# Attention on one core: left slots first with waits of their own, and the 384-wide pieces weighed in float32

**Profiler page.** How to read it: one execution, slowest core, us unless ns; L and a number is a source line. 1 busy time by engine, 2 the same in 40 slices (tenths; PEclk the granted TensorE clock), 3 DMA queues, 4 the chain that set the end, 5 groups by cost and what they waited for, 6 DMA issues and landing times. The chain is left out here.

```text
span 5066.7 us, 84689 instructions
## 1 busy us (share of the span) xinstructions
PE 3697.3 (73%) x28907; PEld 2605.5 (51%) x28907; DVE 3704.5 (73%) x4463; ACT 2570.4 (51%) x4134; POOL 2389.1 (47%) x1532
## 2 busy tenths in 40 slices
PE   2997645555555569948936998999989898994595
PEld 1663224444434446637813665666656565663484
DVE  6993579999999989930067888888888888885101
ACT  1222456666666632222214676777767676784221
POOL 0220268888888832220034666656656666600202
PEclk9998767777777789959958999999999999996697
DMA  2000001001101000024532222222222222202254
GB/s 86 0 0 4 7 21 32 30 29 30 31 29 29 30 28 0 0 96 153 162 118 55 55 54 48 47 49 68 52 64 53 52 53 54 52 10 91 73 181 155
DMA packets 236314, 276.23 MB, mean 55 GB/s; under 512 B 63820, under 2 KB 183557, under 8 KB 234561
## 3 DMA queue, kind: packets, MB, share of 16 engines
q1 hardware_dynamic: 223056, 244.85, 17.8%
q0 software_dynamic: 8704, 24.35, 1.4%
q10 hardware_dynamic: 4224, 2.76, 0.2%
HBM read 152.60 MB, written 36.04 MB: 37 GB/s over the span
## 5 line engine op out<-in xcount | busy, mean ns | idle before, releaser
L2247 DVE TENSOR_TENSOR att_b_prob_low<-att_b_prob,att_b_prob_high 128x1024 f16<-128x1024 f32 (+2 forms) x640 | 780.4, 1220 | 64.0 <-ACT att_b_prob_high L2214 55.2
L2274 DVE TENSOR_REDUCE att_b_neg_max<-att_b_peek 128x1 f32<-128x1024 f32 (+1 forms) x748 | 667.8, 906 | 143.1 <-PE att_b_peek L2102 115.8
L2212 ACT ACTIVATE att_b_prob<-att_b_score,att_soft 128x1024 f32<-128x1024 f32 (+2 forms) x640 | 633.7, 990 | 219.9 <-PE att_b_score L2125 145.7
L1030 PE MATMUL mix_scan_hT<-ident,mix_scan_h 128*128 128x128 f32 x1024 | 248.7, 389 | 536.1 <-DVE mix_scan_h L978 502.1
L2214 ACT ACTIVATE att_b_prob_high<-att_b_score,att_soft 128x1024 f16<-128x1024 f32 (+2 forms) x640 | 630.8, 986 | 10.1 <-PE att_b_o L2153 3.6
L1030 PEld LDWEIGHTS mix_scan_hT<-ident,mix_scan_h 128*128 128x128 f32 x1024 | 172.5, 197 | 650.7 <-DVE mix_scan_h L978 443.9
L2149 PE MATMUL att_b_o<-att_b_vh,att_b_prob_high 128*128 128x65 f16 x4352 | 464.4, 195 | 36.9 <-DVE att_b_prob_low L2247 27.5
L2123 PE MATMUL att_b_score<-att_b_q_both,att_b_k_twice 128*128 128x512 f16 (+3 forms) x1280 | 450.5, 352 | 31.4 <-ACT att_b_prob_high L2214 21.9
L2149 PEld LDWEIGHTS att_b_o<-att_b_vh,att_b_prob_high 128*128 128x128 f16 x4352 | 402.4, 98 | 128.8 <-DVE att_b_prob_low L2247 73.5
L2153 PE MATMUL att_b_o<-att_b_vh,att_b_prob_low 128*128 128x65 f16 x4352 | 463.2, 194 | 0.0
L2151 PE MATMUL att_b_o<-att_b_vl,att_b_prob_high 128*128 128x64 f16 x4352 | 462.7, 193 | 0.0
(11 more groups left out here) (344 smaller groups left out, 9612.7 us busy)
## 6 DMA issues: line engine op xcount, KB each, us to landing
moe_w<-in_L_ffn_W_dram SPq DMA_DIRECT2D x64, 1024.0 KB, 8.1
mix_scan_b_row<-mix_b_rows SPq DMA_DIRECT2D x128, 256.0 KB, 3.2
att_b_crossed<-att_b_raw SPq DMA_DIRECT2D x512, 64.0 KB, 2.0
att_b_q_both<-att_b_halves SPq DMA_DIRECT2D x240, 64.0 KB, 2.0
att_b_k_twice<-att_b_halves SPq DMA_DIRECT2D x240, 64.0 KB, 2.0
moe_slots_in<-moe_route_zero SPq DMA_DIRECT2D x2, 4096.0 KB, 14.6
moe_exp_x<-moe_slots_in SPq DMA_DIRECT2D x32, 256.0 KB, 4.5
moe_slots_out<-moe_exp_y POOLq DMA_DIRECT2D x32, 256.0 KB, 6.5
```

The source lines that it names most:

```text
L1030: last = pe.transpose(hT_ps[:, j * D + m * P:j * D + (m + 1) * P], hs[:, b * W + m * GRP + t * P:b * W + m * GRP + (t + 1) * P], ident[:, :])
L2212: act.activation(prob[:, at:at + width], score[m % 2][:, 0:width], ACT.Exp, scale=soft[:, 0:1])
L2247: dve.tensor_tensor(prob_low[:, at:at + width], prob[:, at:at + width], prob_high[:, at:at + width], ALU.subtract).then_inc(low_ready, 1)
L2274: last = dve.tensor_reduce(neg_max[:, first + col:first + col + 1], peek_bank(kind, s)[:, base:base + nb * P], AX.X, ALU.max, negate=True)
```

**Starting point.**

| | before |
|---|---|
| time, median of 3 runs | 5061.44 us |
| profiled execution | 5068.41 us, span 5066.7 us |
| busy over the span | TensorE 73%, VectorE 73%, ScalarE 51%, GpSimd 47% |
| busy in 3000 to 3400 us, inside attention | TensorE 353.88, VectorE 337.48, ScalarE 274.98, GpSimd 255.30 of 400 us |
| granted TensorE clock, 3000 to 3400 us | 0.96 |
| granted clock, 3350 to 3364, 3364 to 3370, 3370 to 3385 us | 1.00, 0.86, 0.83 |

**Reference program.**

```python
q, k, v = split(x @ W_qkv)            # 16 heads of 64
q, k = apply_rope(q), apply_rope(k)
dots = einsum('bhid,bhjd->bhij', q, k) * 64 ** -0.5
attn = softmax(where(causal, -max, dots), axis=-1)
out = einsum('bhij,bhjd->bhid', attn, v)
out = layernorm(relu(out @ W_o1) @ W_o2) * gamma
```

**Change tried.** It has two parts. First, the order of the peek slots: the left ones of all late query tiles come before all right ones, and the one wait of a slot on queries and keys of its own group becomes two, each for the last 512 tokens that the slot reads (the queries of its tile, the keys up to its last block). Second, the last piece of each query group, which is 384 wide and holds three blocks, is weighed in float32: one exponential, no low part, one float32 product for each block in place of three in float16, against a float32 copy of the values that ScalarE makes beside the float16 one. The float32 probabilities have four buffers instead of two. Their room, with that of the transposed heads, is lent by the first 5120 columns of X, which are stored to DRAM as the attention begins and fetched after the heads.

```diff
+            lent = nc.dram_tensor(f"{name}_lent", (P, BORROWED), F32, kind="Internal").ap()
+            attention_heads(nc, X, ident, dram, rope, xh, xl, unit, per_unit, soft, acc, x_parked, acc_parked, lent,
+                            name + "_b")
...
+        attention_out(nc, X, ident, dram, acc, 1, f"{name}_out1", ((earlier[:, :], acc_parked), (X[:, 0:BORROWED], lent)), fetched)
+        attention_out(nc, X, ident, dram, earlier, 0, f"{name}_out0", (), fetched)
...
-    for i in range(SB, SB + GT, 2):
-        slots += [[left(i)], [left(i + 1)], [right(i, 0), right(i + 1, GRP)]]
-    for i in range(SB + GT, QT):
-        slots += [[left(i)], [right(i, 0)]]
-    return slots
+    slots += [[left(i)] for i in range(SB, QT)]
+    slots += [[right(i, 0), right(i + 1, GRP)] for i in range(SB, SB + GT, 2)]
+    return slots + [[right(i, 0)] for i in range(SB + GT, QT)]
+
+
+def chunks_needed():
+
+    queries, keys = [0], [0]
+    for slot in slots_of_head():
+        queries.append(max(queries[-1], max(i // GT + 1 for i, *_ in slot)))
+        keys.append(max(keys[-1], max((first + nb - 1) // GT + 1 for _, _, _, first, nb, _ in slot)))
+    return queries, keys
...
+WHOLE = [PIECES_S[n][1][0][0] == PIECES_S[n][0] * GT + 2 for n in range(NH)]
+SPLITS = [m for m in range(STEPS) if not WHOLE[m % NH]]
...
+PROBS = 4
+BORROWED = PROBS * SPAN + 2 * GRP
...
+        v = sb("v", [P, 2 * QT * 2 * COL])
+        v_whole = v[:, :].rearrange("p (s e) -> p s e", e=COL)
         v_cols = vh[:, :].rearrange("p (s e) -> p s e", e=COL)
-        prob = sb("prob", [P, 2 * SPAN])
+        prob, headsT = X[:, 0:PROBS * SPAN], X[:, PROBS * SPAN:BORROWED]
...
+        def split(t, m):
+
+            return t * len(SPLITS) + sum(1 for u in SPLITS if u < m) - sum(1 for u in SPLITS if u >= m + STEPS)
...
+                    sp.dma_start(lent, X[:, 0:BORROWED]).then_inc(x_lent, 16)
...
+            pool.memset(v_whole[:, :, ONE:ONE + 1], 1.0).then_inc(masks, 1)
...
-                top = max(i for i, *_ in SLOTS[n])
-                if h == 0 and (n == 0 or top // GT > max(i for i, *_ in SLOTS[n - 1]) // GT):
-                    pe.wait_ge(stacked[0], q_count(p, top // GT + 1))
-                    pe.wait_ge(stacked[1], k_count(p, top // GT + 1))
+                if h == 0 and Q_CHUNKS[n + 1] > Q_CHUNKS[n]:
+                    pe.wait_ge(stacked[0], q_count(p, Q_CHUNKS[n + 1]))
+                if h == 0 and K_CHUNKS[n + 1] > K_CHUNKS[n]:
+                    pe.wait_ge(stacked[1], k_count(p, K_CHUNKS[n + 1]))
...
-                pe.wait_ge(low_ready, piece(t, m + 1))
+                if WHOLE[n]:
+                    pe.wait_ge(expd, piece(t, m + 1))
+                else:
+                    pe.wait_ge(low_ready, split(t, m + 1))
...
+                    whole = slice(m % PROBS * SPAN + at, m % PROBS * SPAN + at + P)
                     at = slice(m % 2 * SPAN + at, m % 2 * SPAN + at + P)
                     s = b * QT * 2 + k * 2 + h
                     first, final = opens and (k, i) == (blocks[0][0], blocks[0][2]), ends and k == Q * GT + i
                     out, out_v = o_cols[:, i, :], o_cols[:, i, 0:HEAD]
+                    if WHOLE[n]:
+                        last = pe.matmul(out, prob[:, whole], v_whole[:, s, 0:HEAD + 1], start=first, stop=final,
+                                         skip_group_check=True)
+                        continue
...
+                if kind == FIRST:
+                    act.wait_ge(x_lent, 16)
...
+                    act.copy(v_whole[:, at:at + GT * 2, 0:HEAD], side_ps[:, :].rearrange("p (s d) -> p s d", d=HEAD))
...
-                at, width = m % 2 * SPAN, width_of(m)
+                to, at, width = m % PROBS * SPAN, m % 2 * SPAN, width_of(m)
                 act.wait_ge(scored, piece(t, m + 1))
-                wait_unless_first(act, low_ready, piece(t, m - 1))
-                act.activation(prob[:, at:at + width], score[m % 2][:, 0:width], ACT.Exp, scale=soft[:, 0:1])
+                if WHOLE[(m - PROBS) % NH]:
+                    wait_unless_first(act, p_done, piece(t, m - PROBS + 1))
+                else:
+                    wait_unless_first(act, low_ready, split(t, m - PROBS + 1))
+                ins = act.activation(prob[:, to:to + width], score[m % 2][:, 0:width], ACT.Exp, scale=soft[:, 0:1])
+                if WHOLE[m % NH]:
+                    ins.then_inc(expd, 1)
+                    return
...
-                    if has_piece(kind, v - 1):
+                    if has_piece(kind, v - 1) and not WHOLE[(v - 1) % NH]:
...
-            if fetch:
-                sp.dma_start(fetch[0][:, :], fetch[1]).then_inc(fetch[2], 16)
+            for to, parked in fetch:
+                sp.dma_start(to, parked).then_inc(fetched, 16)
 
         @block.scalar
         def _(act):
-            if fetched is not None:
-                act.wait_ge(fetched, 16)
+            if not fetch:
+                act.wait_ge(fetched, 2 * 16)
...
+            dve.wait_ge(fetched, 2 * 16)
```

More of the change, by code:

```diff
@@ L1520, in experts_and_attention, with attention_outputs @@
             acc = inner.enter_context(nc.sbuf_tensor(f"{name}_acc", [P, QT * D], F32))
-            attention_heads(nc, ident, dram, rope, xh, xl, unit, per_unit, soft, acc, x_parked, acc_parked, name + "_b")
-            attention_outputs(nc, X, ident, dram, acc, acc_parked, name)
-def attention_outputs(nc, X, ident, dram, acc, acc_parked, name):
+            lent = nc.dram_tensor(f"{name}_lent", (P, BORROWED), F32, kind="Internal").ap()
+            attention_heads(nc, X, ident, dram, rope, xh, xl, unit, per_unit, soft, acc, x_parked, acc_parked, lent,
+                            name + "_b")
+            attention_outputs(nc, X, ident, dram, acc, acc_parked, lent, name)
+def attention_outputs(nc, X, ident, dram, acc, acc_parked, lent, name):
     with ExitStack() as ctx:
@@ L1529, in attention_outputs @@
         fetched = nc.alloc_semaphore(name=f"{name}_fetched")
-        attention_out(nc, X, ident, dram, acc, 1, f"{name}_out1", (earlier, acc_parked, fetched))
-        attention_out(nc, X, ident, dram, earlier, 0, f"{name}_out0", None, fetched)
+        attention_out(nc, X, ident, dram, acc, 1, f"{name}_out1", ((earlier[:, :], acc_parked), (X[:, 0:BORROWED], lent)), fetched)
+        attention_out(nc, X, ident, dram, earlier, 0, f"{name}_out0", (), fetched)
 def combine_for_attention(nc, X, ident, dram, xh, xl, unit, per_unit, soft, x_parked, wide, weight, get, slots_out, name):
@@ L1724 @@
 SLOTS, PIECES_S = slots_of_head(), pieces_of_head()
+Q_CHUNKS, K_CHUNKS = chunks_needed()
 NH = len(PIECES_S)
@@ L1792, in in_turns, with attention_heads @@
     turn(STREAM, 0, AFTER, PAIRS)
-def attention_heads(nc, ident, dram, rope, xh, xl, unit, per_unit, soft, acc, x_parked, acc_parked, name):
+PROBS = 4
+BORROWED = PROBS * SPAN + 2 * GRP
+def attention_heads(nc, X, ident, dram, rope, xh, xl, unit, per_unit, soft, acc, x_parked, acc_parked, lent, name):
     with ExitStack() as ctx:
@@ L1826, in attention_heads @@
         inv = sb("inv", [P, GT])
-        heads, headsT = sb("heads", [P, QT * PAIR]), sb("headsT", [P, 2 * GRP])
+        heads = sb("heads", [P, QT * PAIR])
         score = [ps("score0", SPAN), ps("score1", SPAN)]
@@ L1834, in attention_heads @@
                                           for n in ("crossed_over", "stacked", "shifted"))
-        w_loaded, tables, x_loaded, acc_stored, acc_cleared, wo_loaded, masks, unit_rows, w_step, w_split, qk_projected, raw_ready, rope_step, roped, v_projected, v_high, \
+        w_loaded, tables, x_lent, x_loaded, acc_stored, acc_cleared, wo_loaded, masks, unit_rows, w_step, w_split, qk_projected, raw_ready, rope_step, roped, v_projected, v_high, \
             v_ready, peeked, maxed, min_ready, min_turned, row_ready, scored, expd, low_ready, p_done, \
             inv_ready, o_taken, h_turned, hT_ready, o_ready, added = map(sem, (
-                "w_loaded", "tables", "x_loaded", "acc_stored", "acc_cleared", "wo_loaded", "masks", "unit_rows", "w_step", "w_split", "qk_projected", "raw_ready", "rope_step",
+                "w_loaded", "tables", "x_lent", "x_loaded", "acc_stored", "acc_cleared", "wo_loaded", "masks", "unit_rows", "w_step", "w_split", "qk_projected", "raw_ready", "rope_step",
                 "roped", "v_projected", "v_high", "v_ready", "peeked", "maxed", "min_ready", "min_turned", "row_ready",
@@ L1842, in attention_heads @@
         block = ctx.enter_context(nc.Block())
-        MASKS, Q_STACKS, K_STACKS, CROSSINGS = 6, 4, 6, 4
+        MASKS, Q_STACKS, K_STACKS, CROSSINGS = 7, 4, 6, 4
         qk_count = lambda p, i: p * QK_JOBS + i
@@ L1969, in _ @@
             pool.memset(v_cols[:, :, ONE:ONE + 1], 1.0).then_inc(masks, 1)
-            pool.wait_ge(masks, 4)
+            pool.memset(v_whole[:, :, ONE:ONE + 1], 1.0).then_inc(masks, 1)
+            pool.wait_ge(masks, 5)
             pool.affine_select(out=mask16[:, :], in_=mask16[:, :], compare_op=ALU.is_ge, fill=MASKED, base=0,
```

(6 more changed lines are left out.)

**After the run.** Change in run time: -1.5%.

The kernel takes 4983.62 us (median of four runs, 4975.41 to 4988.62) against 5061.77 us before (median of four runs), a ratio of 0.9847 (95% interval 0.9834 to 0.9860), or 78 us less. The stages ahead of the attention are the same in all kernels and still differ between profiles, so that the attention begins anywhere from 2605 to 2617 us. The attention is therefore also measured by itself, from the first transfer of its weights to the first Relu behind the heads: 1949.3 us before (2616.4 to 4565.7), 1867.1 us after (2612.4 to 4479.5), 82 us less.

A forecast was written before the change was run, and what follows sets the result against it. TensorE and VectorE, in lockstep, were both taken as close to the limit. Hole -72, clock -20, float32 +72, VectorE -40 and lent columns +4 gave about -56 us: 5005 us, between 4955 and 5050.

The forecast's parts named there:

- the hole before the peeks: Before the first left slot of query group 2 each turn: TensorE's 5.4 us wait goes, -72 us in all.
- The clock: After the hole the granted clock is 0.83 for 15 us; without the hole another 15 to 30 return, -20 us.
- The float32 piece, as a cost: In the 384 blocks of the short pieces: float32 products add 60 to 85 us of TensorE, +72 us.
- The float32 piece, as a saving: In the short pieces: VectorE drops 128 subtractions, 109 us; 30 to 45 us less waiting for it, -40 us.
- Lending the columns: Storing and fetching the lent columns, once: 0 to 8 us, +4 us in the sum.
- its sentence on the other side: GpSimd sets the pace, the hole moves to queries of group 3, float32 paid in full: near 5120 us; slower 0.09.

**Why the prediction came out as it did.**

The prediction was 5005 us, between 4955 and 5050, with a chance of 0.86 for faster; the kernel took 4983.62 us, 78 us less than the 5061.77 before. The direction, the range and the main mechanism held. Two terms of the sum did not, the cost and the saving of the float32 piece, and that they had opposite signs was luck.

**The main cause: the hole before the peeks.** TensorE made the peek products ahead of time, and one slot in each turn waited 5.4 us for queries and keys of its own 512 tokens, while it read only older keys. With left slots first and one wait for queries and one for keys, those 5.4 us are gone: the slot starts without a wait, and the idle time before the peek products fell from 118 to 30 us. The kernel before with only this part of the change took 4975.3 us, the whole gain. Both halves are needed. With the separate waits alone, in the old order, it took 5015.6 us, since the keys are then needed two slots later and still come up to 3.2 us late. With the new order and the joint wait it took 5135.7 us, with a hole of 5.4 us and a second one of 3.4 to 5.4 us in nearly every turn. The prediction counted 72 us for the hole; with the order and waits alone the idle time before the peek products was 76 us less.

**The clock.** It was said that the granted clock falls behind the hole and that another 20 us return. In the half turns that hold the place of the hole the mean clock went from 0.93 to 0.98. With the order and waits alone the same 21024 products of the attention kept TensorE busy 1665.2 instead of 1696.2 us, 31 us less, at a clock of 0.97 instead of 0.94 over the attention. But TensorE's idle time in all fell by 59 us only, and not by the 76 that are gone from before the peek products. So hole and clock together gave 90 us in that profile, where 92 were counted, and 14 us of them stay for the clock if the hole is credited with 76. That the 31 us are the clock's alone wasn't isolated.

**The float32 piece, as a cost.** This step failed. TensorE and VectorE were taken to run in lockstep, both close to the limit (88% and 84% busy), so that TensorE's extra work would be paid. It was priced at +72 us: 384 blocks, each two records of 0.12 us instead of three float16 products in 0.09 us. The size was off, since a block took 0.207 us, which makes 44 us. And the term was not to be paid at all: the changed kernel with three float16 products in the place of each float32 one, the low part of these pieces left out and the buffers and waits kept, took 4984.5 us, the same as 4983.6. TensorE then had 28 us less of busy time in the attention (1700.7 to 1672.6) and stood idle 28 us longer before its scores, weighings and peeks. The float32 load of the stationary operand is the longer one, 191 ns for a record against 98 in float16. The Trainium skill, in "TensorE: Matmul & The Clock Gate", section "Weight-path perf modes — Fast Weight Load (FWL) and DoubleRow", says that the fast load is taken with 128 weights and an input type other than FP32; the two durations agree with that rule.

**The float32 piece, as a saving.** This step failed too, in the same way. VectorE loses 128 subtractions, 109 us, and 40 us of less waiting were booked. With these subtractions left out and float16 products throughout, the kernel took 4984.5 us, no less than the 4975.3 with all of them. With the float32 piece alone it took 5061.4 us, a ratio of 1.0003 (0.9993 to 1.0012), so cost and saving come to zero there; on top of the new order and waits they come to 4983.6 against 4975.3 us, a difference within the spread of the runs. The two wrong terms left +32 us in the sum, more than the 21 us by which 5005 lay above 4983.6.

**Why neither is paid.** In the first half of a turn, from the first projection to the eighth, neither TensorE nor VectorE sets the pace, but GpSimd, which rotates the projected queries and keys. This half measures 57.4 to 58.3 us in seven of the eight kernels that were run, whatever TensorE and VectorE have to do in it. In every turn from the second on, in all eight, ScalarE's eighth copy of a projection starts 0.08 to 0.10 us after GpSimd has ended its sixth rotation, and the half lasts as long as the first six rotations and 5.0 to 5.2 us more. That holds for the one exception, too. With the float32 piece alone the half was 56.4 us, as the six rotations took 51.5 us instead of the 53.2 before. The timeline of GpSimd after the change (start us, us, engine, line), at the beginning and the end of six rotations in a row:

```profile
3274.72 1.43 POOL L1895 TENSOR_TENSOR att_b_raw<-att_b_raw,att_b_cos 128x512 f32<-128x512 f32 x1 [27.90 <-DMA att_b_crossed<-att_b_raw]
...
3325.68 1.15 POOL L1902 TENSOR_TENSOR att_b_halves<-att_b_raw,att_b_halves 128x512 f16<-128x512 f32 x1
3326.80 1.26 POOL L1895 TENSOR_TENSOR att_b_raw<-att_b_raw,att_b_cos 128x512 f32<-128x512 f32 x1
```

That is 52.1 us for six rotations, 8.7 us each, without a gap longer than 0.3 us (1.4 us is the longest in any turn of this profile). ScalarE waits for them before it copies the next projection, and the exponentials behind that copy wait with it:

```profile
3322.69 0.58 ACT L2251 ACTIVATE X<-att_b_score,att_soft 128x384 f32<-128x384 f32 x1
3326.93 0.59 ACT L2225 COPY att_b_raw<-att_b_side 128x512 f32<-128x512 f32 x1 [3.65 <-POOL att_b_halves L1902]
```

TensorE's busy share would not have told this: after the change it is busy 54.5 of the 57.7 us of this half, and with float16 products in the place of the float32 ones, 1.2 us less, while the half lasts 57.5 us. In the second half TensorE is busy 50.2 of 53.6 us on the mean. There float16 products take 0.6 us of busy time away, and the half lasts 53.8 us; so TensorE alone is not shown to be the limit there, and why this part of the cost isn't paid stays open. With the float32 piece alone, where the hole is still in it, the second half was 59.8 us against 58.5 before, which takes back what the shorter rotations gave. That GpSimd sets the pace of the first half is read from these rows and from the lengths; a kernel with less work on GpSimd wasn't run. The prediction had named GpSimd in its sentence on the other side, as what would move the hole to the queries of group 3 and give 5120 us. That GpSimd sets the pace is true of half a turn; the rest did not happen. Those queries land in time (the peek products wait 0.2 us for queries in the whole attention), and about the place of the hole the longest idle time is 0.91 us.

**Lending the columns.** Storing and fetching them was counted at 0 to 8 us. From the first transfer of the weights to the first float16 exponential the attention needs 107.8 us after the change and 102.6 with the order and waits alone; with the float32 piece alone it needs 109.7 against 105.6 before. So the store costs 4 to 5 us, once, though two kernels without it differ by 3 us in the same stretch. Behind the heads the rest of the program takes 502.5 us after the change and 501.0 before, so that the fetch costs little or nothing.

**What to carry to other kernels.**

A wait that covers more than the instruction reads can be dearer than any of the work around it: compare, for each wait that recurs, the last operand that comes with the last that is read, and order the jobs so that those with old operands run while the new ones are made. Before a saving on one engine is booked, divide the loop into stretches between fixed events and ask of each which engine runs through it without a gap; a share of busy time over the whole loop (88% for TensorE and 84% for VectorE here) hid that in half of it a third engine set the pace. And put back only one side of a trade, with the buffers kept as they are, before either side is called paid.

**What was not expected of the hardware.**

The same GpSimd instruction on the same shape takes 1.27 or 2.25 us, and the longer ones fall on VectorE's subtractions. GpSimd after the change:

```profile
3300.20 2.25 POOL L1895 TENSOR_TENSOR att_b_raw<-att_b_raw,att_b_cos 128x512 f32<-128x512 f32 x1
3302.41 1.27 POOL L1897 TENSOR_TENSOR att_b_crossed<-att_b_crossed,att_b_sin 128x512 f32<-128x512 f32 x1
3303.76 2.23 POOL L1898 TENSOR_TENSOR att_b_raw<-att_b_raw,att_b_crossed 128x512 f32<-128x512 f32 x1
```

VectorE in the same stretch:

```profile
3300.07 1.25 DVE L2289 TENSOR_TENSOR att_b_prob_low<-X,att_b_prob_high 128x1024 f16<-128x1024 f32 x1
...
3302.78 0.95 DVE L2316 TENSOR_REDUCE att_b_neg_max<-att_b_peek 128x1 f32<-128x768 f32 x1
3303.65 1.22 DVE L2289 TENSOR_TENSOR att_b_prob_low<-X,att_b_prob_high 128x1024 f16<-128x1024 f32 x1
```

The first and the third run beside a subtraction of two SBUF operands and take about 1 us more, nearly the length of the subtraction. The second runs for most of its time beside small operations of VectorE and a maximum, whose large operands are in PSUM, and takes 1.27 us. In the whole attention of this profile the first three instructions of a rotation took 1.26 to 1.28 us whenever no subtraction ran beside them. It goes both ways: VectorE's 1024-wide subtraction took 1.22 us on the mean without GpSimd at work beside it and 1.46, at most 2.3, with GpSimd at work all along. The Trainium skill, in "GPSIMD Engine Reference", section "1. Specifications", says that GpSimd's interfaces to SBUF are shared with VectorE, with contention against VectorE instructions that have two SBUF inputs; these rows agree. So the subtractions that the float32 piece removes do shorten the rotations a little, and the ones that stay run longer. The five groups of the rotation sum to 963.2 us after the change (165.7 + 210.0 + 188.5 + 232.0 + 167.0) and to 986.7 with the order and waits alone (180.3 + 202.8 + 191.2 + 240.2 + 172.2). It is 1.6 us a turn over 15 turns for all eight rotations, and the first half of a turn, which six of them fill, went from 57.9 to 57.7 us. In the old order it was more: with the float32 piece alone the groups sum to 948.5 us against 986.8 before, and this half went from 58.3 to 56.4 us.
